# The output projection of the last attention layer: fp32 products, or bf16 products in three parts

## The diff under test

The projection's weights move from `pw` to the end of `fw`, so that they arrive as two bf16 parts; each of the twelve pieces grows from 836 to 921 columns, and `pw` shrinks by 1024 columns. ScalarE writes the transposed chunk as bf16 (the high part), VectorE subtracts it from the chunk in PSUM and writes the low part, and TensorE makes three bf16 products for each tile in place of one fp32 product. Both parts share the space of the fp32 buffer. The bank of a chunk is written again only after VectorE's subtraction. Two mask loads count on the semaphore of the constants instead of one of their own.

```diff
+FW["y"] = 1024
+FOFF["y"] = sum(FW.values()) - FW["y"]
...
+        aTh, aTl = [[aT[:, c, 256 * i:256 * i + 256].bitcast(BF16) for c in range(2)] for i in range(2)]
...
-        def pe_out(pe, s, b, nchunk, wo, n_on):
+        def pe_out(pe, s, b, nchunk, n_on):
             pe.wait_ge(s["on"], b * n_on + n_on)
             for c in range(nchunk):
                 if c >= 2:
-                    pe.wait_ge(Z["at"], s["cb"] + b * nchunk + c - 1)
+                    pe.wait_ge(Z["al"], b * nchunk + c - 1)
                 for q in range(QT):
                     last = nc.tensor.transpose(bank(c % 2, 128, off=128 * q), attn[:, q, 128 * c:128 * c + 128], identf[:])
                 last.then_inc(Z["atp"], 1)
                 if c:
-                    pe_out_chunk(pe, s, b, c - 1, nchunk, wo)
-            pe_out_chunk(pe, s, b, nchunk - 1, nchunk, wo)
+                    pe_out_parts(pe, b, c - 1, nchunk)
+            pe_out_parts(pe, b, nchunk - 1, nchunk)
+
+        def pe_out_parts(pe, b, c, nchunk):
+            pe.wait_ge(Z["al"], b * nchunk + c + 1)
+            wh, wl = fw("y", 128 * c, 128), fw("y", 128 * c, 128, fl)
+            for q in range(QT):
+                o = bank(7, 128, off=128 * q)
+                ah, al_ = [part[c % 2][:, 128 * q:128 * q + 128] for part in (aTh, aTl)]
+                nc.tensor.matmul(o, ah, wh, start=(c == 0 and q == 0), stop=False, skip_group_check=True)
+                nc.tensor.matmul(o, ah, wl, start=False, stop=False, skip_group_check=True)
+                last = nc.tensor.matmul(o, al_, wh, start=False, stop=(c == nchunk - 1), skip_group_check=True)
+            last.then_inc(Z["op"], 1)
...
-                nc.scalar.activation(aT[:, c % 2, :], bank(c % 2), ACT.Copy).then_inc(Z["at"], 1)
+                nc.scalar.activation(aTh[c % 2], bank(c % 2), ACT.Copy).then_inc(Z["at"], 1)
...
             n = NH[l] * DIM[l] // 128
+            for c in range(n):
+                dve.wait_ge(Z["at"], s["cb"] + b * n + c + 1)
+                nc.vector.tensor_tensor(aTl[c % 2], bank(c % 2), aTh[c % 2], ALU.subtract).then_inc(Z["al"], 1)
             dve.wait_ge(Z["op"], s["cb"] + b * n + n)
             dve_res(dve, l, s, b)
...
-        stage = work[:, 5120:5120 + STAGE]
+        stage = work[:, 4992:4992 + STAGE]
...
-            dve.wait_ge(in_c, 16 * 9)
+            dve.wait_ge(in_c, 16 * 11)
```

More of the change, by code:

```diff
@@ L52 @@
 _at = 0
-for _n, _w in (("wv0", 512), ("wv1", 128), ("wv2", 128), ("wv3", 1024), ("wo0", 512), ("wo1", 128), ("wo2", 128), ("wo3", 1024),
+for _n, _w in (("wv0", 512), ("wv1", 128), ("wv2", 128), ("wv3", 1024), ("wo0", 512), ("wo1", 128), ("wo2", 128),
                ("w2_0", 256), ("sw3", 512), ("w3", 1024), ("w2_2", 1152)):
@@ L183, in build @@
         in_w = sem("in_w")
-        in_mask = sem("in_mask")
         in_pw = sem("in_pw")
@@ L193, in build @@
         DEN = "mxp mx sT ex pl pv rc on"
-        Z = sems("z_", "nmc nm nmt nmT atp at op")
+        Z = sems("z_", "nmc nm nmt nmT atp at al op")
         done = sem("done")
@@ L782, in pe_attn @@
                 pe.wait_ge(F[3]["c"], 1)
-            pe_out(pe, s, b, NH[l] * DIM[l] // 128, f"wo{l}", 16)
+            pe_out(pe, s, b, NH[l] * DIM[l] // 128, 16)
         def pe_dense(pe, l):
@@ L1531, in fw @@
         def fw(f, off, n, part=fh):
-            return part[:, FOFF[f"f{f}"] + off:FOFF[f"f{f}"] + off + n]
+            at = FOFF[f if f == "y" else f"f{f}"] + off
+            return part[:, at:at + n]
         def pe_router(pe, f, b):
@@ L2352, in _ @@
             sp.dma_start(bits[:], A["bits"]).then_inc(in_c, 16)
-            sp.dma_start(mk8[:], A["mk8"]).then_inc(in_mask, 16)
-            sp.dma_start(mr8[:], A["mr8"]).then_inc(in_mask, 16)
+            sp.dma_start(mk8[:], A["mk8"]).then_inc(in_c, 16)
+            sp.dma_start(mr8[:], A["mr8"]).then_inc(in_c, 16)
             sp.dma_start(identf[:], A["identf"]).then_inc(in_w, 16)
@@ L2419, in _ @@
         def _(act):
-            act.wait_ge(in_c, 16 * 9)
+            act.wait_ge(in_c, 16 * 11)
             act.wait_ge(c0["neg"], 1)
@@ L2454, in _ @@
             last.then_inc(c0["seq"], 1)
-            dve.wait_ge(in_mask, 32)
             dve.wait_ge(const, 6)
@@ L2569, in layout @@
     t["pw"] = np.concatenate([I["L0_xattn_Wv"], I["L1_xattn_Wv"].T, I["L2_xattn_Wv"].T, wv3,
-                              chunks(I["L0_xattn_Wout"]), I["L1_xattn_Wo"].T, I["L2_xattn_Wo"].T, chunks(I["L3_xattn_w_out"]),
+                              chunks(I["L0_xattn_Wout"]), I["L1_xattn_Wo"].T, I["L2_xattn_Wo"].T,
                               chunks(I["L0_ffn_W2"].reshape(256, D)), chunks(I["L1_ffn_shared_w3"].T),
@@ L2580, in layout @@
                               I["L3_ffn_router_w"].T, I["L3_ffn_expert_w"].transpose(1, 0, 2).reshape(D, -1),
+                              chunks(I["L3_xattn_w_out"]),
                               np.zeros((D, B * STAGES_PER_BATCH * STAGE - NFW), f)], 1)
```

## The computation

```python
def _L3_xattn_ref(x, context, ln_gamma, ln_beta, w_q, w_kv, w_out, b_out, gate):
    xn = _layernorm(x, ln_gamma, ln_beta)
    q = (xn @ w_q).reshape(B, SQ, NUM_HEADS, DIM_HEAD)
    k, v = jnp.split(context @ w_kv, 2, axis=-1)        # then split into heads
    scores = jnp.einsum('bqhd,bkhd->bhqk', q * SCALE, k)
    attn = jax.nn.softmax(scores, axis=-1)
    out = jnp.einsum('bhqk,bkhd->bqhd', attn, v).reshape(B, SQ, INNER)   # INNER = 1024
    out = out @ w_out + b_out                            # the projection that is changed
    return out * jnp.tanh(gate[0])
...
x = x + _L3_xattn_ref(_layernorm(x, axis=-1), ctx_1024, ...)
```

## The kernel as it stood

| what | before |
|---|---|
| median of 3 runs | 1390.79 us (1387.93 to 1393.49) |
| the profiled execution's own time | 1394.15 us |
| its span in the profile | 1392.4 us |
| busy: TensorE products (PE), weight loads (PEld) | 1138.7 us, 740.5 us |
| busy: VectorE (DVE), ScalarE (ACT), GpSimd (POOL) | 860.3 us, 711.7 us, 638.8 us |
| mean granted clock of TensorE | 0.894 |
| share of PE, DVE, POOL, ACT in the chain that ended last | 58%, 21%, 10%, 5% |

### Profiler output for the unedited kernel

One profiled execution on the slowest core, in us unless ns is written; L12 is line 12 of the kernel. 1 busy time (PEld: TensorE's weight loads), 2 busy tenths in 40 slices (PEclk: granted clock), 3 DMA queues, 4 the chain that ended last, 5 costly groups with the idle time before them and its releaser, 6 DMA issues.

```text
span 1392.4 us, 25240 instructions
## 1 busy us (share of the span) xinstructions
PE 1138.7 (82%) x9597; PEld 740.5 (53%) x9714; DVE 860.3 (62%) x2249; ACT 711.7 (51%) x1438; POOL 638.8 (46%) x642
## 2 busy tenths in 40 slices
PE   4478979989987799988799977668887969888766
PEld 2235555655655475544566744335554536656666
DVE  3666666777447823454577755447788765564498
ACT  2246756757763401444454424446866745555355
POOL 1235565656763451445322225433545554554356
PEclk9689999999995557999899989869999979999888
DMA  5000000000000100000000000000000000000000
GB/s 181 0 1 14 26 13 14 14 26 14 26 11 22 39 0 0 2 1 1 14 1 1 1 0 1 1 17 15 1 1 1 1 1 1 1 2 1 1 9 25
DMA packets 6180, 17.60 MB, mean 13 GB/s; under 512 B 1836, under 2 KB 2434, under 8 KB 5724
## 3 DMA queue, kind: packets, MB, share of 16 engines
q1 hardware_dynamic: 6060, 15.98, 3.8%
HBM read 14.85 MB, written 1.05 MB: 11 GB/s over the span
## 4 chain that ended last, share of the span: by engine, by line
PE 58%; DVE 21%; POOL 10%; ACT 5%; issue 5%; SPq 1%; DMA 0%; POOLq 0%; another core or an unknown queue 0%; DVEq 0%; ACTq 0%
POOL P L1006 4%; DVE xn L266 3%; PE ps L970 3%; DVE mx L728 3%; PE ps L1801 3%; PE ps L1958 2%; PE ps L1948 2%; PE ps L1949 2%; DVE mx L1164 2%; PE ps L1947 2%; PE ps L1227 2%; PE ps L1155 2%; POOL rstd L282 2%; PE ps L1229 2%; PE ps L1228 2%
## 5 line engine op out<-in xcount | busy, mean ns | idle before, releaser
L1006 POOL TENSOR_TENSOR P<-P 128x512 bf16<-128x512 f32 (+1 forms) x304 | 351.9, 1173 | 326.5 <-ACT P L991 325.3
L988 ACT ACTIVATE P<-ps 128x512 bf16<-128x512 f32 (+1 forms) x272 | 161.9, 595 | 95.3 <-PE ps L1229 32.1
L991 ACT ACTIVATE P<-ps 128x512 f32<-128x512 f32 (+1 forms) x272 | 161.8, 595 | 31.5 <-POOL P L1006 31.5
L1164 DVE TENSOR_REDUCE mx<-ps 128x1 f32<-128x589 f32 x128 | 97.1, 767 | 78.7 <-PE ps L1158 76.9
L728 DVE TENSOR_REDUCE mx<-ps 128x6 f32<-128x462 f32 x144 | 79.9, 581 | 75.1 <-PE ps L714 38.3
L266 DVE TENSOR_SCALAR xn<-x,mv,rstd 128x128 f32<-128x128 f32 x128 | 70.4, 611 | 28.9 <-POOL rstd L282 28.8
L2157 POOL TENSOR_SCALAR work<-work 128x512 f32<-128x512 f32 x36 | 35.0, 971 | 96.1 <-DVE work L2115 96.1
L1155 PE MATMUL ps<-work,xh 128*128 128x512 bf16 x123 | 50.1, 411 | 20.9 <-DVE mx L1164 10.6
L2195 PE MATMUL ps<-fh,xh 128*128 128x128 bf16 x256 | 50.2, 235 | 15.8 <-DVE x L2324 12.8
L2038 ACT ACTIVATE work<-ps,cols 128x512 f32<-128x512 f32 x72 | 47.4, 688 | 21.2 <-PE ps L1949 20.7
L825 PE MATMUL ps<-V,P 128*128 128x27 bf16 (+2 forms) x320 | 32.5, 175 | 30.4 <-POOL P L1006 30.2
(11 more groups left out here) (426 smaller groups left out, 3781.7 us busy)
## 6 DMA issues: line engine op xcount, KB each, us to landing
work<-in_fw SPq DMA_DIRECT2D x12, 418.0 KB, 3.2
pw<-in_pw SPq DMA_DIRECT2D x1, 3264.0 KB, 12.4
attn<-in_selB SPq DMA_DIRECT2D x4, 308.0 KB, 3.7
x<-in_x SPq DMA_DIRECT2D x1, 1024.0 KB, 4.8
attn<-in_g SPq DMA_DIRECT2D x1, 1024.0 KB
out_x<-x SPq DMA_DIRECT2D x4, 256.0 KB, 2.1
attn<-in_g SPq DMA_DIRECT2D x1, 512.0 KB
V<-in_ctxP SPq DMA_DIRECT2D x1, 462.0 KB, 4.9
```

Source lines behind the costliest of these rows:

```text
L988: nc.scalar.activation(Ph[n % 3][0:rows, :], src, ACT.Exp, **kw)
L991: nc.scalar.activation(Pf[n % 2][0:rows, :], src, ACT.Exp, **kw).then_inc(s["ex"], 1)
L1006: nc.gpsimd.tensor_tensor(Pl[n % 3][0:rows, :], Pf[n % 2][0:rows, :], Ph[n % 3][0:rows, :], ALU.subtract).then_inc(s["pl"], 1)
L1164: nc.vector.tensor_reduce(mx[:, q, h:h + 1], ps[:, p:p + 512 + KC], AX, ALU.max).then_inc(L[0]["mx"], 1)
```

## Measured

New time over old: 1.0048, so close to no change.

| | before | after |
|---|---|---|
| median, 13 runs each | 1390.79 us (1386.42 to 1396.01) | 1399.03 us (1395.00 to 1401.68) |
| ratio to before, 95% interval | | 1.0048 (1.0035 to 1.0061) |
| the profiled execution, its span | 1394.15 us, 1392.4 us | 1399.19 us, 1397.4 us |
| VectorE busy | 860.3 us | 883.9 us |
| mean granted clock of TensorE | 0.894 | 0.890 |

The kernel is slower by about half a per cent: 0.48% of 1390.79 us is 6.7 us. The two medians lie further apart, by 8.2 us; the ratio and its interval decide here.

The account below looks back on a forecast made before the run. The prediction took TensorE to set the changed stage's pace, its gain becoming a wait. Stage 3 us, half of 2.5 us for wider splits and nothing for the smaller load summed to 4 us more: 1394 us, range 1387 to 1403.

Parts of the forecast that it names:

- the mechanism in the stage: Projection stage: copy, subtraction, products and next transposes alternate on two buffers; 2.70 us for two chunks, so TensorE's gain becomes a wait.
- the stage's term: Projection stage: each batch's stage ends about 0.75 us later, 3 us over four batches.
- the term for the wider pieces: Twelve weight splits on VectorE, 836 to 921 columns: 2.5 us more work, half of it counted in the time.
- the half per cent that was held most likely: Whole kernel: time within 0.5% of before, chance 0.70; faster had 0.09, slower 0.21.
- the 1.12 us that the forecast gave TensorE alone: Projection stage, per chunk: transposes 0.44 us plus twelve bf16 products about 0.68 us, without waits.
- The step that mis-sized it: Projection stage: first products start and last end later; walked through eight chunks, a batch ends about 0.75 us later.
- the smaller fp32 load ends nothing: Weight loading: the smaller fp32 load was seen to end nothing, so no time was counted for it.
- The way to a clear loss: Projection stage: waiting TensorE gets half clock, chunks cost twice 1.12 us; for half of 32 chunks 15 us, about 1405 us.

## Review

### Why the prediction came out as it did

The forecast was 4 us more, 1394 us, with a loss in the new projection stage; measured were 0.48% more, 6.7 us of 1390.79. Direction and range held, and the mechanism in the stage was right; the size of the stage's term was too small, the term for the wider pieces too large, and an edit that costs as much as the stage was left out. That the total lies within the half per cent that was held most likely, by 0.02%, is luck: the loss from the left-out edit wasn't in the sum, and the two losses overlap.

**Main cause.** Two edits each make the kernel slower by nearly as much as the whole change does (ratio 1.0048), and together hardly more than either. The first is the stage's ring of two: only two PSUM banks and two buffers alternate. With the mask loads put back on their own semaphore, so that the new stage, its wider weight pieces and the smaller fp32 load remain, the kernel took 1396.14 us, ratio 1.0036. With all of the change, but four banks and buffers and the products issued two chunks behind their transposes, it took 1391.42 us, ratio 0.9990, about 8 us less than the changed kernel. The second is the merging of two small mask loads into the semaphore of the constants: alone, in the unchanged kernel, it took 1397.85 us, ratio 1.0043.

**The stage's mechanism was right.** The claim was that TensorE's gain turns into a wait, since copy, subtraction, products and transposes form a loop with two buffers: 2.70 us for two chunks. The chain of the changed kernel, where the clock is full, shows 2.71 us (subtraction 0.691 us against the 0.69 forecast; bf16 products of 128 columns follow each other at 0.055 to 0.056 us, forecast 0.055). The Trainium skill, "TensorE: Matmul & The Clock Gate", section "Wait — 56ns, not 53.3ns?", gives about 56 ns for products of 128 columns back to back at full clock; the trace agrees, with its 55 to 56 ns. With the subtraction left out a chunk took 1.11 us, which is the 1.12 us that the forecast gave TensorE alone.

**Its size was too small.** Forecast were 0.75 us a batch, 3 us in all; the four stages went from 50.30 to 54.57 us, 4.3 us. The step that mis-sized it took full clock throughout, by the first batch of the profile before, whose granted clock was 1.00; in the other three it was 0.81 to 0.87. Batch by batch the stage grew by 1.6, 1.1 and 1.9 us and shrank by 0.3 us, while its clock went from 1.00 to 0.87, 0.87 to 0.88, 0.87 to 0.77 and 0.81 to 0.86: the batch whose clock hardly moved lost 1.1 us, the two whose clock fell lost more. Nor does all of it belong to the new stage. Merged mask loads alone, with the fp32 stage of before, already lengthen the four stages to 52.74 us; with separate mask loads the new stages take 55.75 us. So the new stage adds 5.4 us where the fp32 one had kept its clock, and 1.8 us where that one had lost some of it.

**The wider weight pieces cost less than the term for them.** Counted were 2.5 us more of VectorE and half of that in the time. VectorE's splits grew by 1.6 us (24.2 to 25.8), and with the fp32 stage put back, pieces of 836 and of 921 columns gave ratios of 1.0045 and 1.0041: no cost that can be told from nothing. That the smaller fp32 load ends nothing was right: alone it gave 1.0007.

**What the forecast left out.** It had no term for the mask loads. At the start they cost nothing that shows: with and without the merge the chain of the first 15 us runs through the issue of loads to the load of `attn`, which begins at 10.1 us. But between the last addition of the third block's feed-forward layer and the first transposes of the projection, a stretch in which no instruction changed, 90.8 us passed in all four profiles of kernels with separate mask loads and 95.0 us in six of the seven with merged ones; in the seventh, where TensorE was kept at work through a wait there, it was 93.4 us. In that stretch TensorE was at half clock in other places: eight products that had run at half clock (1.87 us) ran at full clock (1.05 us), so that two of GpSimd's additions instead of one met VectorE's normalization (3.44 us instead of 2.50), TensorE idled 3.69 us for it instead of 1.09, and the sixteen products behind took 3.38 us instead of 1.95. The Trainium skill, "GPSIMD Engine Reference", section "1. Specifications", says that GpSimd shares its interfaces to SBUF with VectorE and that they contend in some kinds of VectorE instruction. The trace fits, as the same four instructions of a normalization with no GpSimd work beside them took 1.11 us; whether they are of those kinds no run here shows.

**The way to a clear loss, half clock through half of the chunks, came only in small.** In two of the four stages the granted clock did fall (1.00 to 0.87, 0.87 to 0.77). But in each batch of the changed kernel half clock was over after two or three steps from copy to copy; from there on the clock was full, and the steps took 1.11 and 1.59 us by turns. The mean granted clock went from 0.894 to 0.890.

**What stays open.** Why merged mask loads move the later schedule wasn't isolated; the edit also takes away a semaphore and one of VectorE's waits. The traces show one VectorE instruction in the third block's feed-forward layer that begins 0.47 us after its neighbour in all seven kernels with merged loads and 0.34 us in all four with separate ones, with no releaser in the profile, and 53 us on TensorE has full clock where it had half; whether that shift of 0.13 us is the trigger wasn't tried. Where the two losses fail to add up can be seen: ahead of the first projection the merged loads alone cost 4.2 us, with either stage; from there to the end, 225.4 us before, merged loads alone cost 2.1 us, the new stage alone 4.3 us, both together 2.9 us. Why TensorE's clock falls so in each isn't settled. Filling the 3.69 us wait with dummy products gave the sixteen products their clock back and took 1.6 us off the stretch, but the stages grew by 1.5 us and the kernel took 1399.58 us. The ring of four was run with merged mask loads alone, not with separate ones.

### What to carry to other kernels

When a stage trades engine time for a further step in a loop, size the loop, not the engine: add up every step from one use of a buffer to the next, divide by the number of buffers, and give it more buffers before judging the trade. Read every hunk of a diff, those that only move a wait as well: where TensorE's clock falls and recovers all along the kernel, a small shift in the schedule can cost a few tenths of a per cent (0.43% here for two mask loads; the smaller weight load, 0.07%, can't be told from nothing). Try each edit alone, and the change without it, before a cause is named: here the visible one and the invisible one cost 0.36% and 0.43%, and together 0.48%.

### What the runs showed of the hardware

A shift of about 0.13 us in one VectorE instruction was followed, 53 us later, by TensorE at full instead of half clock for eight products (1.05 us with merged mask loads, 1.92 us in the kernel before, repeated), and in the end by 4.2 us more between the third block and the projection. That the one caused the other isn't shown. That stretch was the same to within 0.03 us in every profile of either kind (the one with added products aside), although their first splits began up to 7 us apart. A normalization by VectorE of four 128x128 tiles took 1.11 us with GpSimd idle, 2.50 us beside a scaling and one addition of GpSimd's, 3.44 us beside the scaling and two additions. Executions of one unchanged kernel differ by more than either edit costs: over 21 runs of the kernel before, the two at a mean granted clock of 0.900 took 1387.03 and 1387.17 us, the four at 0.889 to 0.891 took 1394.23 to 1397.72 us.
